# Embedding tower on one core: the third scanned table is summed one stretch later

**Trace summary.** How to read it: one execution, slowest core, us unless ns; L and a number is a source line. 1 busy time by engine, 2 the same in 40 slices (tenths; PEclk the granted TensorE clock), 3 DMA queues, 4 the chain that set the end, 5 groups by cost and what they waited for, 6 DMA issues and landing times.

```text
span 176.6 us, 2446 instructions
## 1 busy us (share of the span) xinstructions
PE 141.3 (80%) x888; PEld 104.4 (59%) x888; DVE 118.2 (67%) x229; ACT 78.4 (44%) x106; POOL 110.8 (63%) x112
## 2 busy tenths in 40 slices
PE   0007993059997889988795879999999999999994
PEld 0003331026675657775574648787877878788883
DVE  4968736997887589929999595459638826543101
ACT  2005994002584218825293262557729655114120
POOL 2777777777777777778777877777779772000000
PEclk9999999999999999999999999999999999999999
DMA  5999999999999999453112642415510110000000
GB/s 200 400 211 394 312 370 361 264 350 378 355 323 362 396 369 314 143 189 104 36 37 60 148 161 50 139 33 182 175 31 15 22 37 15 0 0 0 4 0 2
DMA packets 12449, 30.65 MB, mean 174 GB/s; under 512 B 3510, under 2 KB 7638, under 8 KB 10518
## 3 DMA queue, kind: packets, MB, share of 16 engines
q1 hardware_dynamic: 7872, 26.48, 43.7%
q0 software_dynamic: 3456, 3.55, 8.7%
q10 hardware_dynamic: 1110, 0.48, 1.3%
HBM read 30.21 MB, written 0.13 MB: 172 GB/s over the span
## 4 chain that ended last, share of the span: by engine, by line
PE 41%; DMA 30%; DVE 16%; SPq 7%; issue 4%; ACT 1%; DVEq 0%
DMA scan_all<-scan_dram 13%; DMA rows<-in_tbl 10%; PE ps_h1b L817 10%; PE ps_h1a L817 9%; PE ps_others L835 9%; DMA rows<-in_small_tables 6%; DVE scan_sums L591 5%; PE ps_look L769 3%; SPq L330 2%; PE ps_pairs L805 2%; SPq L357 2%; PE ps_others L786 2%; PE ps_look L740 2%; DMA number_and_count<-in_ids_slots 2%; DVE sums L632 1%
## 5 line engine op out<-in xcount | busy, mean ns | idle before, releaser
L407 POOL DMA_INDIRECT gathered<-in_tbl,index x108 | 110.6, 1024 | 35.8 <-issue 32.3
L817 PE MATMUL ps_h1a<-z,W_sb 128*128 128x256 f32 x128 | 32.1, 392 | 3.4 <-DVE z L585 3.4
L817 PE MATMUL ps_h1b<-z,W_sb 128*128 128x256 f32 x128 | 30.7, 385 | 0.0
L817 PEld LDWEIGHTS ps_h1a<-z,W_sb 128*128 128x128 f32 x128 | 23.6, 194 | 8.9 <-issue 6.2
L835 PE MATMUL ps_others<-W_sb,h 128*128 128x256 f32 x120 | 28.4, 379 | 0.0
L817 PEld LDWEIGHTS ps_h1b<-z,W_sb 128*128 128x128 f32 x128 | 23.4, 190 | 4.2 <-issue 1.5
L539 DVE SCALAR_TENSOR_TENSOR picked<-row_all,number_and_count,ps_look 128x512 bf16<-128x512 uint8 x24 | 17.7, 741 | 10.6 <-PE ps_look L740 10.6
L835 PEld LDWEIGHTS ps_others<-W_sb,h 128*128 128x128 f32 x120 | 21.6, 190 | 2.6
L756 PE MATMUL ps_pairs<-block_rows,distance_sb 3*128 3x256 bf16 x48 | 9.8, 339 | 15.2 <-DMA block_rows<-block_parts 14.1
L424 ACT ACTIVATE onehot<-ps_pairs,number_and_count 128x1024 bf16<-128x1024 f32 x12 | 13.4, 1114 | 19.4 <-PE ps_pairs L756 18.8
L591 DVE TENSOR_REDUCE scan_sums<-rows 128x33 f32<-128x2112 f32 x9 | 20.9, 2345 | 1.4 <-DMA rows<-in_tbl 1.4
(11 more groups left out here) (74 smaller groups left out, 149.1 us busy)
## 6 DMA issues: line engine op xcount, KB each, us to landing
rows<-in_tbl SPq DMA_DIRECT2D x9, 1056.0 KB, 18.7
rows<-in_small_tables SPq DMA_DIRECT2D x6, 1152.0 KB, 10.0
block_all<-block_dram SPq DMA_DIRECT2D x4, 768.0 KB, 12.1
scan_all<-scan_dram SPq DMA_DIRECT2D x5, 384.0 KB, 4.2
gathered<-in_tbl,index POOLq DMA_INDIRECT x108, 5.3
row_all<-row_dram SPq DMA_DIRECT2D x8, 192.0 KB
W_sb<-in_W SPq DMA_DIRECT2D x1, 1024.0 KB, 21.8
ones_sb<-in_ones SPq DMA_DIRECT2D x1, 536.0 KB, 15.7
```

The costliest lines, as they stand in the source:

```text
L407: pool.indirect_dma_start(gathered[:, b, n, :], None, tables[GATHERED[f]], bass.IndirectOffsetOnAxis(index[:, t * TILE_CHUNKS + c, f:f + 1 ...
L817: last = pe.matmul(ps_h1[n // 2][:, n % 2 * TB:(n % 2 + 1) * TB], W1_sb[:, k, n * P:(n + 1) * P], z[:, b, k, :], start=(k == 0), stop=(k = ...
```

**Old kernel.**

| | before |
|---|---|
| device time, median of 3 runs | 178.69 us (178.35 to 178.86) |
| device time of the profiled execution | 178.4 us |
| span of the profiled execution | 176.6 us |
| TensorE matmuls busy | 141.3 us (80%) |
| VectorE busy | 118.2 us (67%) |
| ScalarE busy | 78.4 us (44%) |
| GpSimd busy (108 gathers) | 110.8 us (63%) |
| granted TensorE clock | 1.00 (2.4 GHz) |

**Computes.**

```python
e = jnp.stack([tbl_f[ids[:, f]] for f in range(32)], axis=1)
s = jnp.sum(e, axis=-1)
z = s[:, ROW] * s[:, COL]                      # 496 pairs i < j
h = jnp.concatenate([z, dense_ctx], axis=1)    # 512 wide
h = jnp.maximum(h @ W_top1 + b_top1, 0.0)      # 512
h = jnp.maximum(h @ W_top2 + b_top2, 0.0)      # 256
y = h @ W_top3
```

**Patch.** The third table (s = 2) is summed in stretch 3 in place of stretch 2, so `LATE` is (0, 1, 3) and the number of the table is its place in `LATE`. Tile 3 looks up two scanned tables instead of three and gathers seven fields instead of six: two more gathers, 110 in all. Stretch 2 takes the order of work of the stretches without a sum, and stretch 3 that of the late ones, in all engines. Since stretch 2 is no longer late, tile 2's output isn't weighed within it; VectorE weighs it at the head of stretch 3, ahead of the first sum. The loads of the table stay where they are in the DMA queue's program.

```diff
-SCANNED_IN = [0, 1, 2, 3, 3, 3, 3, 3]
+SCANNED_IN = [0, 1, 2, 2, 3, 3, 3, 3]

-LATE = (0, 1, 2)
+LATE = (0, 1, 3)
...
             for t in range(TILES - 1):
                 ahead = t + 2 < TILES
                 if t in LATE:
-                    sum_scanned(t, 0)
-                    sum_scanned(t, 1)
+                    s = LATE.index(t)
+                    if t and t - 1 not in LATE:
+                        weigh_tile(t - 1)
+                    sum_scanned(s, 0)
+                    sum_scanned(s, 1)
                     pick_rows(t + 1, 2)
                     if t == 0:
                         build_scan_onehot(1)
                         dve.wait_ge(third_weights_in, 16)
-                    sum_scanned(t, 2)
-                    split_scanned(t)
+                    sum_scanned(s, 2)
+                    split_scanned(s)
                     if t:
                         sum_gathered(t + 1)
                         split_gathered(t + 1)
```

**Predicted.** VectorE was taken to bound up to tile 2's stretch, then TensorE alone at 15.0 us a tile. Tile 4 going on at 121.15 against 120.25 made it 0.9 us later: 179.6 us, range 178.4 to 181.0.

**Effect.** Slower: a run takes 0.65% more time than it did.

| | before | after |
|---|---|---|
| device time, median of 20 runs each | 178.56 us (178.06 to 179.82) | 180.35 us (178.53 to 181.69) |
| ratio after / before | | 1.0065, 95% interval 1.0043 to 1.0088 |
| profiled execution: device time, span | 178.4, 176.6 us | 179.42, 177.6 us |
| TensorE, VectorE, GpSimd busy | 141.3, 118.2, 110.8 us | 141.0, 118.7, 113.1 us |

The kernel became slower.

A forecast was written before the change was run, and what follows sets the result against it.

The forecast's parts named there:

- The stretch of tile 2 loses its waits: Tile 2's stretch becomes TensorE-bound; 0.6 us off the start, so tile 2 goes on at 84.5 instead of 85.07.
- a third off the one-hot's 1.08 us: Tile 3's one-hots use two tables, not three: a third of 1.08 us, part of the estimated 0.6 us gain.
- VectorE is through with its one-hot builds at 100.8: After tile 2 goes on, VectorE's second one-hot build ends 16.7 us later, less about 0.4 us: 100.8.
- with the weighing at 101.6: Tile 2's weighing, 0.77 us on VectorE, now stands ahead of the table sums, moving 100.8 to 101.6.
- From the first sum to the next first layer it is 19.55 us: The late stretch keeps its earlier 19.55 us, so tile 4's first layer goes on at 121.15.
- The net is 0.9 us: Tile 4 goes on at 121.15 against its second half due at 120.25: 0.9 us later, all behind unchanged.
- The two gathers, about 2.5 us of GpSimd: The two added gathers cost GpSimd about 2.5 us, taken to lie off the path.
- The strongest way to the other side: Late stretch shrinks through VectorE's slack, sums start near 98.4, stall avoided is kept: about 176.5 us; faster given 0.15.

**Why the prediction was right, and what it left out.**

The kernel became slower, by 1.8 us by the medians of all runs (180.35 against 178.56 us) and by 1.0 us at full clock. The forecast was 179.6 us in a range of 178.4 to 181.0, and slower.

**The main cause is the late start of the table sums in the stretch of tile 3.** That stretch is set by VectorE: 7 us of sums, their split, the gathered sums and the picks all have to be done before TensorE can transpose tile 4's sums. With the change, these sums start behind two one-hot builds and a weighing (3.4 us, 98.06 to 101.49) that don't stand before the sums of the stretch of tile 2. With nothing else changed but the two builds moved into VectorE's waits one stretch earlier, the kernel took 177.60 us in place of 180.35 (at full clock 177.58 in place of 179.39), and tile 4's first layer went on 2.16 us sooner after tile 2's. That is as fast as the kernel with the smaller look-up and the two gathers alone, whose sums stay in the stretch of tile 2 (177.68 us at full clock), so the two builds in front of the sums account for the whole cost of the move, as far as these few runs can tell.

The steps, one by one:

- *The stretch of tile 2 loses its waits, and tile 2 goes on at 84.5 instead of 85.07, as the look-up numbers of tile 3 are a smaller transfer and a smaller one-hot.* Right: 84.65, and no wait up to 98.39. The gain was 0.42 us where 0.6 had been taken, and a third off the one-hot's 1.08 us did not come: it began 0.34 us earlier and took 1.00 us.
- *VectorE is through with its one-hot builds at 100.8 and with the weighing at 101.6.* Right: the weighing starts at 100.80, the first sum at 101.49.
- *From the first sum to the next first layer it is 19.55 us, so tile 4 goes on at 121.15.* It went on at 120.78, 0.37 us sooner, 19.29 us after the first sum. The 0.26 us less in that stretch is nearly all the split of the gathered sums, 0.76 us in place of 1.01.
- *The net is 0.9 us, as tile 4's second half used to be due at 120.25 and all behind it is the same.* That it came out so close is in part luck. At the point of the forecast the loss was only 0.53 us (120.78 against 120.25). Another 0.33 us came in tile 4's own stretch, which had been taken as unchanged, and made it 0.86 us at the start of tile 5 (135.26 against 134.40). A half of that 0.33 us is only in the dating: the chain puts eight instructions without a wait ahead of them at 119.39, TensorE's timeline at 119.23, and by the timeline the two parts are about 0.7 and 0.2 us. The stretch of tile 5 added 0.17 us more (15.19 us in place of 15.02), 1.03 us in all.
- *The two gathers, about 2.5 us of GpSimd, lie off the path.* Right: GpSimd was busy 2.3 us more, and with only them and the smaller look-up the kernel took 177.73 us against 178.37 us, 0.5% faster. Moving the sums alone is then worth 1.71 us of loss at full clock (177.68 to 179.39 us, 5 and 6 runs), and the other half of the change gives 0.67 us back.
- *The strongest way to the other side, a late stretch that begins its sums near 98.4, where tile 2's stretch ends, because VectorE has slack, at 176.5 us.* It didn't happen, since VectorE's program has the slack ahead of the pair products and the builds behind them. The edit that moves the builds into the slack brought 177.60 us.

**What the sum left out is TensorE's clock.** The forecast counted waits at their length and the clock as full throughout. The waits inside the late stretch and at its two ends were 1.74, 1.78, 0.80, 0.47 and 1.14 us before; now the longest is 3.66 us. Behind it (3.62 us) the granted clock fell to 0.5 (1.2 GHz) in the profiled execution of a second set of runs of the changed kernel; that drop lasted 3.4 us and cost 0.97 us, and the runs at a mean clock of 0.99, 10 of 26, took 0.92 us more than those at full clock. Ten more, at 0.98, took 2.0 us more; the profiled one had a second drop, at tile 2, behind a wait of 1.78 us. With eight unused matmuls in the long wait, 3 of 23 runs were below full clock in place of 20 of 26, and the median was 179.2 us where the changed kernel took 180.4 us: the matmuls that do no work made the kernel about 1.2 us faster. The drop at tile 2 stands ahead of them and became rare too, so how much of this is due to the filled wait stays open.

The Trainium skill, "TensorE: Matmul & The Clock Gate", section "Part 1: The HAM clock gate", says that the clock has two states and is set by how busy TensorE has been recently. The traces here agree: 1.00 and 0.50 are the levels of the stretches, and TensorE was busy only 0.45 of the 2 us from 110 to 112, ahead of the fall.

So the forecast of 0.9 us held at full clock (1.0 us), with the luck told above, and the median has 0.8 us more, from runs at a lower clock. The term that the sum put at nothing is what a lower clock costs.

A lower clock doesn't cost the same everywhere. In the kernel before, the runs at 0.99 took 178.46 us against 178.35 us at full clock; in the changed kernel they took 180.31 against 179.39 us. With the smaller look-up and the two gathers alone, where no such wait in the late stretch is longer than 1.70 us, 7 of 12 runs were at 0.99 or less, but those at 0.99 took only 0.11 us more. So the length of the longest wait does not by itself set how often the clock falls; what a drop costs differs more between these kernels. The profiled run at 0.981 shows one possible reason: a drop at 85 to 88 us lies in the stretch of tile 2, which TensorE now sets and which took 15.31 us in place of 13.74 us; before, VectorE set it and TensorE could catch up. That the drops of the kernel before lie there was not seen, as its profiled execution had none.

Open: why three runs with the filled wait took 181.6 us, 2.4 us more than the others, at a mean clock of 0.991. None of them was profiled.

**What to carry to other kernels.**

When a block of work is moved to another stretch of a software pipeline, write down what stands in front of it on its own engine in the new place: here 3.4 us of builds and weighing, not the 7 us of sums, decided the sign. Work which is needed only later belongs into that engine's waits ahead of the block, and that was worth 1.8 us here at full clock. A wait of TensorE can cost more than its length, as the clock may fall behind it (0.97 us here): read the granted clock of many runs, since one profile at full clock doesn't show it. And where a forecast meets the measured time, compare it point by point too: here two errors of 0.37 and 0.33 us went against each other.

**What the runs showed of the hardware.**

- A TensorE wait of 3.62 us was followed by 3.4 us at a granted clock of 0.5, which began 0.6 us after the matmuls had started again. It is not certain in each execution: the profiled one of the first set of runs of the same kernel waited 3.66 us and stayed at 1.00.
- Shorter waits can bring it too: with waits of 0.64, 1.70 and 0.47 us between 92 and 97.5 us, the clock was 0.50 from about 98 to 101.4, and a single wait of 1.78 us was followed by a drop at 85 to 88 us. The kernel before waited 1.74 us at the same place and stayed at 1.00.
- A drop of the same length does not cost the same everywhere: 0.97 us behind the third table's look-up, about 1.6 us in the stretch of tile 2 that TensorE sets.
